# Expert rows scattered to per-expert regions sequence by sequence during the dense layer, in place of one scatter of all rows during the attention stage

**Profiler page.** How to read it: one execution, slowest core, us unless ns; L and a number is a source line. 1 busy time by engine, 2 the same in 40 slices (tenths; PEclk the granted TensorE clock), 3 DMA queues, 4 the chain that set the end, 5 groups by cost and what they waited for, 6 DMA issues and landing times.

```text
span 1084.1 us, 20142 instructions
## 1 busy us (share of the span) xinstructions
PE 1043.3 (96%) x6194; PEld 901.8 (83%) x6194; DVE 773.4 (71%) x1772; ACT 388.9 (36%) x786; POOL 426.6 (39%) x400
## 2 busy tenths in 40 slices
PE   5999999998999999899998999999999999999995
PEld 4899989897999899778776888888888888878774
DVE  5777787887788866876746877777777777754745
ACT  1644463636354625533211232322223232532300
POOL 2853473546264533128874010101001000188876
PEclk9999999999999999899999999999999999999998
DMA  9253565448445726546794265515346241355546
GB/s 301 95 190 126 183 209 195 133 143 234 151 133 177 222 90 216 146 130 195 248 284 165 83 227 179 199 55 193 117 134 200 95 155 53 124 93 83 93 74 145
DMA packets 114147, 169.91 MB, mean 157 GB/s; under 512 B 17152, under 2 KB 87680, under 8 KB 113920
## 3 DMA queue, kind: packets, MB, share of 16 engines
q1 hardware_dynamic: 93696, 121.40, 36.0%
q0 software_dynamic: 20352, 47.23, 15.8%
HBM read 97.46 MB, written 71.14 MB: 156 GB/s over the span
## 4 chain that ended last, share of the span: by engine, by line
PE 68%; issue 10%; POOL 10%; DVE 5%; DMA 5%; ACT 0%; POOLq 0%; SPq 0%; DVEq 0%; ACTq 0%
PE wide L2012 18%; PE wide L566 17%; PE bank L566 12%; PE bank L2012 9%; POOL first_half L1413 3%; PE bank L2037 3%; POOL slot_rows_scratch L1431 3%; DMA slot_rows_scratch<-ring,slot 2%; POOL x_second L1413 2%; PE bank L2005 1%; PE wide L1482 1%; PE bank L678 1%; DMA ring<-xn_scratch 1%; POOL x1b L1413 1%; POOL rsy L1423 1%
## 5 line engine op out<-in xcount | busy, mean ns | idle before, releaser
L2012 PE MATMUL wide<-expert_ring,xsT 128*128 x642 | 172.0, 404 | 2.1 <-DVE xsT L2101 1.3
L2012 PEld LDWEIGHTS wide<-expert_ring,xsT 128*128 128x128 f32 x642 | 114.5, 190 | 22.7 <-issue 2.8
L2070 ACT ACTIVATE gsT<-bank 128x512 fp32r<-128x512 f32 x71 | 42.7, 601 | 241.3 <-PE bank L2037 241.3
L1895 POOL DMA_DIRECT2D expert_ring<-experts_scratch x24 | 17.2, 718 | 261.0 <-DVE slots_h L2119 193.8
L2113 DVE TENSOR_TENSOR slots_h<-wide,expert_bias 128x512 f32<-128x512 f32 x71 | 49.1, 691 | 75.0 <-PE wide L2012 74.8
L1431 POOL DMA_INDIRECT slot_rows_scratch<-ring,slot x64 | 68.4, 1069 | 50.8 <-DVE slot L1840 30.8
L549 POOL TENSOR_TENSOR folded_matrix<-fold,folded_matrix 128x512 fp32r<-128x512 f32 x48 | 64.2, 1343 | 37.1 <-ACT folded_matrix L745 34.2
L546 POOL TENSOR_TENSOR rsa<-vea,half 128x1 f32<-128x1 f32 x32 | 21.7, 680 | 96.3 <-DVE vea L947 95.3
L566 PE MATMUL wide<-xnT,pT 128*128 128x512 f32 (+2 forms) x288 | 59.4, 354 | 0.0
L2012 PEld LDWEIGHTS bank<-expert_ring,gsT 128*128 128x128 f32 x432 | 56.2, 189 | 3.5 <-issue 0.3
L566 PE MATMUL bank<-w,hT 128*128 128x264 f32 x456 | 58.1, 284 | 0.0
(11 more groups left out here) (294 smaller groups left out, 2545.9 us busy)
## 6 DMA issues: line engine op xcount, KB each, us to landing
experts_scratch<-folded_matrix SPq DMA_DIRECT2D x24, 1024.0 KB, 5.0
expert_ring<-experts_scratch POOLq DMA_DIRECT2D x24, 1024.0 KB, 6.1
raw<-in_expert_weights SPq DMA_DIRECT2D x24, 512.0 KB, 7.2
xs_ring<-slot_rows_scratch SPq DMA_DIRECT2D x71, 128.5 KB, 2.1
slot_results_scratch<-ys_ring SPq DMA_DIRECT2D x71, 128.0 KB, 2.1
slot_rows_scratch<-zeros SPq DMA_DIRECT2D x23, 385.5 KB, 7.8
ring<-xn_scratch SPq DMA_DIRECT2D x16, 514.0 KB, 4.6
xn_scratch<-u SPq DMA_DIRECT2D x16, 512.0 KB, 7.5
```

Of the source, the lines that this page charges most:

```text
L1895: pool.dma_start(keep["experts"][:, 1 - slot, :, at].bitcast(F32), scr["experts"][bass.ds(e, 1), :, :, at].rearrange("e p h n -> (e p) h n ...
L2012: ins = mm(o, parts[i], moving, start=(first and q == 0), stop=(last and q == 2))
L2070: return nc.scalar.activation(o, i, ACT.Copy)
```

**Old kernel.**

- Time, median of 3: 1086.86 us (1084.93 to 1087.02)
- Profiled execution: 1085.83 us
- Its span: 1084.1 us
- TensorE matmul busy: 1043.3 us, 96%
- VectorE busy: 773.4 us, 71%
- GpSimd busy: 426.6 us, 39%
- ScalarE busy: 388.9 us, 36%
- DMA: 169.91 MB, 157 GB/s

**Computes.**

```
x = L0_attn_x                                   # 4 sequences x 1024 tokens x 256
xn = layernorm(x)
x = x + attention0(xn) + ffn0(xn)               # causal attention; 256 -> 1024 -> 256
xn = layernorm(x)
x = x + attention1(xn) + moe(xn)

def moe(xn):                                    # 8 experts, 256 -> 512 -> 256, the 2 best of each token
    scores = softmax(xn @ Wg.T)
    w, i = top_k(scores, 2);  w = w / w.sum(-1)
    gates = (one_hot(i, 8) * w[..., None]).sum(1)
    g = silu(lora_in(xn, W1, b1, A1, B1)) * lora_in(xn, W3, b3, A3, B3)
    return einsum('te,ted->td', gates, lora_out(g, W2, b2, A2, B2))
```

**Patch.** There is no longer one packed order of slots that needs all counts. Each expert has a region of 33 tiles in the slot scratch (REGION), and running counts (count_to) go from sequence to sequence. So the slots of a sequence are known when its own router scores are: VectorE (CH:0, CH:1) and TensorE (CN:0) work them out in every turn of the dense layer, and GpSimd scatters the sequence's rows straight from the chip (SC:0 to SC:15), the first eight with the first gate in the last column, then, after VectorE has changed that column (TH), the second eight, during the next sequence's turn. The buffer of rows takes the next input only when both have landed. The double store, the gate stores, the clearing of all slots and the rings are gone; each region's partial tile is cleared by a scatter of zeros (ZR), and the spare tiles by one DMA (CL). Tables (TB) tell which row tile belongs to which slot tile, and SyncE loads each slot tile at an address from a register. Results are still stored packed.

```diff
+REGION = TOKENS // P + 1
+SPARE = SLOTS_T - TOKENS * TOPK // P
+ROWS_T = E * REGION + SPARE
+SLOTS = ROWS_T * P
...
-        AV:2 W1:4 W1:5 TP:3 S:5 FC:1 LT:2 EP:4 SA:2 W1:6 W1:7 TP:4 ST:0+ AV:3 SA:3 ST:1+ FC:2 S:6 EP:5 LT:3
-        AV:4 W2:0 ST:2+ W2:1 TP:5 FC:3 W2:2 EP:6 ST:3+ VA:0+ LT:4 EP:7 W2:3 SA:4 AV:5 X1:0 TP:6 W1:8 S:7 SA:5
-        FC:4 W1:9 LT:5 W1:10 NM:0+ W1:11 AV:6 W1:12 EP:8 TP:7 SA:6 W1:13 W1:14 FC:5 LT:6 EP:9 W1:15 XT:0+
+        AV:2 W1:4 W1:5 TP:3 S:5 FC:1 LT:2 EP:4 TH:0- SA:2 W1:6 W1:7 TP:4 AV:3 SA:3 FC:2 S:6 EP:5 LT:3
+        AV:4 W2:0 W2:1 TP:5 FC:3 W2:2 EP:6 LT:4 EP:7 W2:3 SA:4 AV:5 X1:0 TP:6 W1:8 ST:0+ ST:1+ S:7 ST:2+ SA:5
+        FC:4 W1:9 ST:3+ LT:5 W1:10 VA:0+ W1:11 AV:6 NM:0+ W1:12 EP:8 TP:7 SA:6 W1:13 W1:14 FC:5 LT:6 EP:9 W1:15 XT:0+
         AV:7 EP:10 X1:1 SA:7 FC:6 W2:4 XT:1+ LT:7 EP:11 NM:1+ W2:5 N1:0 VV:0+ VV:1+ PT:0+ N1:1 W2:6 EP:0+ PT:2+ XT:2+
-        X1:2 FC:7 W2:7 TG:0- XT:3+ X1:3 S:0+ VV:2+ VV:3+ S:1+ EP:1+ PT:1+ N1:2 TP:0+ VV:4+ VV:5+ PT:3+ S:2+ AV:0+
-        W1:0+ N1:3 TK:0 SA:0+ TP:1+ S:3+ EP:2+ W1:1+ LT:0+ AV:1+ F1:0 W1:2+ TP:2+ EP:3+ VV:6+ VV:7+ FC:0+ W1:3+ S:4+
+        X1:2 FC:7 W2:7 XT:3+ X1:3 S:0+ VV:2+ VV:3+ S:1+ EP:1+ PT:1+ N1:2 TP:0+ VV:4+ VV:5+ PT:3+ S:2+ AV:0+
+        W1:0+ N1:3 TK:0 CH:0 SA:0+ TP:1+ S:3+ EP:2+ W1:1+ LT:0+ CH:1 AV:1+ TG:0 F1:0 W1:2+ TP:2+ EP:3+ VV:6+ VV:7+ FC:0+ W1:3+ S:4+
...
-        ES:2 SA:1 ES:3 SA:2 FA:4 SA:3 ES:4 ES:5 SA:4 FA:5 ES:6 VA:0+ ES:7 XT:0+ SA:5 SA:6 ES:8 FA:0+ ES:9 X1:0
+        SC:0- SC:1- SC:2- ES:2 SC:3- SC:4- SA:1 SC:5- SC:6- SC:7- ES:3 SA:2 FA:4 SC:8- SC:9- SA:3 SC:10- ES:4 SC:11- ES:5
+        SC:12- SC:13- SA:4 FA:5 SC:14- SC:15- ES:6 ES:7 SA:5 VA:0+ XT:0+ SA:6 ES:8 FA:0+ ES:9 X1:0
         SA:7 X1:1 ES:10 ES:11 X1:2 X1:3 FA:1+ XT:1+ ES:0+ XT:2+ ES:1+ FA:2+ XT:3+ SA:0+ F1:0 FA:3+
     """,
     "sync": """
-        LX:0+ LW:2 LW:3 SM:1 LL:4 LL:5 LW:4 SM:2 CL:0+ SX:0 SM:3 CL:1+ LW:5 LL:0+ CL:2+ CL:3+ SM:4 CL:4+ LW:0+
-        LL:1+ SM:5 SX:1 LL:2+ SN:0 SG:0- LW:1+ SM:0+ LL:3+ CL:5+ SN:1
+        LW:2 LW:3 SM:1 LL:4 LL:5 LX:0+ LW:4 SM:2 SX:0 SM:3 LW:5 LL:0+ SM:4 LW:0+
+        LL:1+ SM:5 SX:1 LL:2+ SN:0 LW:1+ SM:0+ LL:3+ SN:1
     """,
 }
...
-            "xn1": nc.dram_tensor("xn1_scratch", [TOKENS, TOPK, ROW], F32).ap(),
+            "xn1": nc.dram_tensor("xn1_scratch", [TOKENS // 2, DIM], F32).ap(),
             "x2": nc.dram_tensor("x2_scratch", [TOKENS // 2, DIM], F32).ap(),
             "xs": nc.dram_tensor("slot_rows_scratch", [SLOTS, ROW], F32).ap(),
-            "ys": nc.dram_tensor("slot_results_scratch", [SLOTS, DIM], F32).ap(),
+            "ys": nc.dram_tensor("slot_results_scratch", [SLOTS_T * P, DIM], F32).ap(),
...
-                    for h in range(2):
-                        sp.wait_ge(xn1_stored[b % 2][h], 16 * TOPK * (b // 2))
+                    sp.wait_ge(xn1_stored[b - 2], 32)
+                    for k in range(TOPK):
+                        sp.wait_ge(*rows_moved(b - 2, k))
...
-            elif kind == "CL":
-                if m == 0:
-                    sp.wait_ge(zeros_ready, 1)
-                end = min((m + 1) * CLEAR, SLOTS_T)
-                sp.dma_start(scr["xs"].rearrange("(p s) d -> p s d", p=P)[:, m * CLEAR:end, :],
-                             zeros[:].unsqueeze(1).to_broadcast([P, end - m * CLEAR, ROW])).then_inc(cleared, 16)
...
-            elif kind == "SN":
+            elif kind == "SN" and b < 2:
                 rows_of = slice(4 * n, 4 * n + 4)
                 sp.wait_ge(xn1_ready, TPB * b + 4 * n + 4)
-                for k in range(TOPK):
-                    sp.dma_start(xn1_b[OF[b]][:, rows_of, k, 0:DIM], xb[:, b % 2, rows_of, 0:DIM]).then_inc(xn1_stored[b % 2][n], 16)
-            elif kind == "SG":
-                sp.wait_ge(gates_ready, b + 1)
-                for k in range(TOPK):
-                    sp.dma_start(xn1_b[OF[b]][:, :, k, DIM:ROW], keep["gates"][:, k, tiles_of(b)].unsqueeze(2),
-                                 allow_slow_non_contiguous=True).then_inc(gates_stored, 16)
+                sp.dma_start(xn1_b[b][:, rows_of, :], xb[:, b % 2, rows_of, 0:DIM]).then_inc(xn1_stored[b], 16)
         return unit
...
+            for scatter in scatters:
+                pool.wait_ge(*scatter)
...
+            elif kind == "SC":
+                k, t = n // TPB, n % TPB
+                if k == 0:
+                    pool.wait_ge(slots_ready, b + 1)
+                    pool.wait_ge(gates_ready, b + 1)
+                else:
+                    pool.wait_ge(gates_turned, b + 1)
+                pool.wait_ge(xn1_ready, TPB * (b + 1))
+                nc.gpsimd.indirect_dma_start(
+                    out=scr["xs"], in_=xb[:, b % 2, t, 0:ROW], in_offset=None, bounds_check=SLOTS - 1,
+                    out_offset=bass.IndirectOffsetOnAxis(ap=keep["slot"][:, k, TPB * OF[b] + t:TPB * OF[b] + t + 1], axis=0)
+                    ).then_inc(moved[b % 2][k], 16)
...
+            elif kind == "CN":
+                pe.wait_ge(chain_in, 64)
+                pe.wait_ge(chosen_ready, b + 1)
+                o, done = g_free(u)
+                moving = both[:].rearrange("p t e -> p (t e)")
+                mm(o[:, 0:TPB * E], before_rows[:], moving, start=True, stop=True)
+                mm(o[:, TPB * E:2 * TPB * E], ones[:], moving, start=True, stop=True).then_inc(done, 1)
...
+            elif kind == "CH" and n == 0:
+                if b == 0:
+                    dve.wait_ge(chain_in, 64)
+                every = keep["iota8"][:].unsqueeze(1).to_broadcast([P, TPB, E])
+                for k in range(TOPK):
+                    last = tt(chosen[:, k], idx[:, k, :].unsqueeze(2).to_broadcast([P, TPB, E]), every, ALU.is_equal)
+                own(last)
+                tt(both[:], chosen[:, 0], chosen[:, 1], ALU.add).then_inc(chosen_ready, 1)
+            elif kind == "CH":
+                o, count_to = g_full(u[:1] + ("CN", 0)), keep["count_to"]
+                within, tile_sum = (o[:, i * TPB * E:(i + 1) * TPB * E].rearrange("p (t e) -> p t e", e=E) for i in range(2))
+                nc.vector.tensor_copy(upto[:, 0, 0, :], count_to[:])
+                own(nc.vector.tensor_copy(upto[:, 0, 1:, :], tile_sum[:, 0:TPB - 1, :]))
+                for j in range(3):
+                    k, step = j % 2, 1 << j
+                    nc.vector.tensor_copy(upto[:, 1 - k, 0:step, :], upto[:, k, 0:step, :])
+                    own(tt(upto[:, 1 - k, step:, :], upto[:, k, step:, :], upto[:, k, 0:TPB - step, :], ALU.add))
+                tt(count_to[:], upto[:, 1, TPB - 1, :], tile_sum[:, TPB - 1, :], ALU.add)
+                tt(both[:], upto[:, 1], within, ALU.add).then_inc(taken_g((b, "CN", 0))[0], 1)
+                hold(dve, v_held, *taken_g((b, "CN", 0)))
+                for k in range(TOPK):
+                    last = tt(chosen[:, k], chosen[:, k], both[:], ALU.mult)
+                own(last)
+                for k in range(TOPK):
+                    last = nc.vector.reduce_sum(slotf[:, k, :], chosen[:, k], AX.X)
+                own(last)
+                nc.vector.tensor_copy(keep["slot"][:, :, tiles_of(b)], slotf[:]).then_inc(slots_ready, 1)
             elif kind == "TG":
-                g0, g1 = (keep["gates"][:, k, tiles_of(b)] for k in range(TOPK))
                 dve.wait_ge(ed_ready, b + 1)
-                ts(g1, ed[:], 1.0, None, ALU.add).then_inc(g_step, 1)
+                ts(gate1[:], ed[:], 1.0, None, ALU.add).then_inc(g_step, 1)
                 hold(dve, v_held, g_step, 2 * b + 1)
-                nc.vector.reciprocal(g0, g1).then_inc(g_step, 1)
+                nc.vector.reciprocal(x[:, :, DIM], gate1[:]).then_inc(g_step, 1)
                 hold(dve, v_held, g_step, 2 * b + 2)
-                tt(g1, g0, ed[:], ALU.mult).then_inc(gates_ready, 1)
+                tt(gate1[:], x[:, :, DIM], ed[:], ALU.mult).then_inc(gates_ready, 1)
+            elif kind == "TH":
+                hold(dve, v_held, gates_ready, b + 1)
+                hold(dve, v_held, *rows_moved(b, 0))
+                nc.vector.tensor_copy(x[:, :, DIM], gate1[:]).then_inc(gates_turned, 1)
         return unit
-    def stored(engine, b):
...
-        SC:0 SC:1 SC:2 SC:3 SC:4 SC:5 SC:6 SC:7 SC:8 SC:9 SC:10 LE:0 YS:1 SC:11 SC:12 SC:13 SC:14 SC:15
-        SC:16 YS:3 SC:17 LE:1 SC:18 SC:19 LE:2 SC:20 SC:21 YS:5 SC:22 SC:23 YS:7 SC:24 SC:25 SC:26 SC:27
-        SC:28 SC:29 SC:30 SC:31 YS:9 YS:11 YS:13 YS:15
+        ZR:0 ZR:1 ZR:2 ZR:3 ZR:4 ZR:5 ZR:6 ZR:7 LE:0 LE:1 LE:2 YS:1 YS:3 YS:5 YS:7 YS:9 YS:11 YS:13 YS:15
     """,
     "sync": """
-        LC:0 LC:1 LC:3 LX:0 LC:2 RG:0 RG:1 RG:2 RG:3 RG:4 RG:5 RG:6 RG:7 RG:8 RG:9 RG:10 RG:11 RG:12 SX:0 RG:13 SX:1 RG:14 LX:1 RG:15 SX:2
+        LC:0 LC:1 LC:3 LX:0 LC:2 CL:0 SX:0 SX:1 LX:1 SX:2
         SX:3
     """,
...
 TURN = {
     "tensor": """
-        UT:0 FC:7@3 W2:7@3 BP:0 BP:1 UT:1 UT:2 BP:2 UT:3
+        UT:0 FC:7@3 W2:7@3 BP:0 BP:1 UT:1 CN:0@3 UT:2 BP:2 UT:3
     """,
     "scalar": """
```

(142 more changed lines are left out.)

153 lines of the change are left out of this document (74 added, 79 removed).

**After the run.** New time over old: 1.0723, so slower.

The kernel with the change takes 1166.02 us (median of 9; 1159.95 to 1167.26), the kernel before 1086.69 us (median of 10). The ratio is 1.0723, with a 95% interval from 1.0699 to 1.0746: 79 us slower. The forecast was 1082 us.

The account below looks back on a forecast made before the run. The prediction took TensorE to bound the kernel nearly everywhere. Its terms, -4 - 1 - 1 + 1.5, came to about -4.5 us, or 1082 us, with a range of 1074 to 1094 us.

Parts of the forecast that it names:

- TensorE bounds the kernel: Nearly everywhere: TensorE is busy 99 to 100 us of a 102 us dense turn, so savings count only where TensorE waits.
- The start of the experts: With no scatters there, 4 of TensorE's 5 us of idle time go, and 1 us of slow clock.
- The start of the second attention: Around 440 to 480 us TensorE lacks 3.5 us; a shorter VectorE slot chain, despite the hold, gains 1 us at most.
- Each of three dense turns: Added scatters on GpSimd (20 us) and short VectorE steps (3 us) cost TensorE only 0.5 us a turn.
- The strongest way to the other side: VectorE's hold and GpSimd's late powers stall TensorE 3 to 4 us every turn and at the attention's start: about 1094 us.

**Why the prediction was wrong.**

**The main cause is a buffer that is held too long.** The kernel slowed from 1086.7 to 1166.0 us. The change scatters a sequence's rows from the same buffer into which the next but one sequence is loaded, and spreads the sixteen scatters through the following turn, the last behind work that itself waits. The load of the next sequence was issued 4 and 6 us after a lora product near the turn's end (159.86 and 264.84 us) before, and 56 us after the same product with the change (216.84 and 346.14 us). VectorE then waited 12.6 us for its data, a ready store stood 16 us behind the load in SyncE's queue, and TensorE was idle for 14 us in each of two turns. With the same scatters fed from another tile, so that the load needed not wait, the kernel took 1133.1 us: 33 of the 79 us. With the last two scatters only moved ahead in GpSimd's list it took 1147.0 us; with no scatters in the dense turns, but the load still waiting for their places in the list, 1136.5 us; with that wait gone too, 1112.3 us.

**The rest** is bounded by the same runs. With the load free, taking the dense turns' scatters away as well brings 1133.1 down to 1112.3 us: 21 us for the scatters on GpSimd's queue and VectorE's hold, that is its wait until the first eight scatters of a sequence have landed, ahead of changing the gate column. How these 21 us part was not settled: with the hold alone gone the kernel took 1151.0 us, 15 us less, but with the load free, the hold gone and TensorE's product for the running counts moved two units later it took 1127.8 us, only 5 us under the free load. The last 25 us, 1112.3 against 1087.2 us, stay with no scatter in the dense turns. In that trace the dense layer still takes 14 us more than before, the start of the second attention, where the last sequence's scatters stay, 12 us more, and the 71 expert tiles 2 us more. TensorE is idle in that run for 2.6 us ahead of the counts' product in each of three turns and for 1.8, 3.5 and 1.8 us just behind it, and for 3.7 and 7.7 us in the attention. No run took the counting chain itself out, so its share of the 25 us is read from these gaps and not shown.

Point by point:

- *TensorE bounds the kernel, so DMA saved is worth nothing by itself.* Nothing contradicts it, but it was not tested by itself: the change moved 22 MB less and took 79 us more, and no run saved the traffic alone.
- *The start of the experts gains 5 us, since GpSimd's last scatters delay VectorE and so the first slot tile.* Wrong: this stretch changed by 0.4 us, from 104.6 to 104.3 us between the first product with lkT and the first slot tile, and the gaps behind it stayed (2.58 and 1.26 us became 2.07 and 1.00 us). The 13.5 us of waits for the power were real but lay in VectorE's slack; by the traces what put the split late was VectorE's own list, 10.1 us of sums and normalisations ahead of it, of which 0.61 us was a wait for GpSimd. The slow clock stayed as well: the granted clock in the 15 us from 654 us is 0.77, where it was 0.89 in the 15 us from 580 us before, and 18 products took 7.21 us instead of 5.96 us.
- *The start of the second attention gains 1 us.* Wrong in sign: it lost 10.4 us. TensorE waits 3.75 us there ahead of the counts' product and 7.28 us for v, behind VectorE's hold for the last sequence's first eight scatters. The hold was named, but taken to be paid for by the shorter slot chain. Leaving it out gave nothing back, though: the time from the first bias product to the first slot tile was 154.7 us without it and 154.0 us with it (144.0 us before). ScalarE, which changes the rows in the same buffer, then waited 9.39 us for the last scatters to land, and TensorE 6.55 us behind it. So it is the row buffer, held by the scatters, that is waited for here as well; no run freed it for the last sequence.
- *Each of three dense turns loses 0.5 us.* This is the step that failed: the dense layer lost 65 us instead of 1.5 us. The two turns that load another sequence went from 103.2 to 129.4 us on average, some fifty times the charge, and 12 us came ahead of them and behind them. The sum weighed busy times, 20 us on GpSimd's 50 and 3 us on VectorE's 76, against what the engines had free. It left out the lines of the diff in which SyncE's load waits for both groups of scatters, and what stands behind that load in its queue.
- *The strongest way to the other side: the hold and late powers cost 3 to 4 us a turn, 1094 us.* The mechanism was there at this size: TensorE was idle for 3.5 to 3.7 us for hT behind the hold, and with the hold left out a turn took 3.5 to 3.7 us less. But the larger one was not seen, and so 1166 us lay far outside the range of 1074 to 1094 us.

**What to carry to other kernels.**

When a change makes a second consumer read a buffer later, find every transfer that refills this buffer and everything queued behind it; busy time on the consumer's engine says nothing about that cost. A unit in a fixed list delivers when the list comes to it: with no scatter issued in the dense turns, the places of the scatters in the list still cost 24 us (1136.5 against 1112.3 us). And a wait seen on an engine that is not the bottleneck is a gain only if the bottleneck's own wait ends with it: here VectorE's 13.5 us of waits for GpSimd went, and the stretch got 0.4 us shorter.

**What was not expected of the hardware.**

After a pause of 14 us TensorE came back slowly: the granted clock is 0.50 from 229.90 to 233.00 us, the lower of its two levels (1.2 of 2.4 GHz), and six products took 2.93 us instead of 1.67 us. Busy time in two windows of the kernel with the change (window, length, busy us of TensorE, weight loads, VectorE, ScalarE and GpSimd, then the granted clock, the DMA share and GB/s):

```profile
216.00:229.90 13.90, 0.01 (x1) 0.02 (x1) 4.68 (x13) 2.37 (x5) 1.66 (x2) 0.65 0.68 229
229.90:233.00 3.10, 3.10 (x8) 2.52 (x9) 2.95 (x5) 3.10 (x7) 1.82 (x2) 0.50 0.35 137
```

A difference of 128x8 elements took VectorE 1.26 us in a dense turn, and 0.16 us at the start of the attention, where GpSimd was idle. VectorE's rows, and then GpSimd's of the dense turn:

```profile
278.92 1.26 DVE L1033 TENSOR_TENSOR diff<-top 128x8 f32<-128x8 f32 x1
...
506.58 0.16 DVE L1033 TENSOR_TENSOR diff<-top 128x8 f32<-128x8 f32 x1
```

```profile
278.70 1.44 POOL L531 TENSOR_TENSOR lora_parts<-lora,lora_parts 32x512 fp32r<-32x512 f32 x1 [0.18 <-POOL lora_parts L528]
```

VectorE's slow step and GpSimd's sum ran side by side. The Trainium skill, SBUF — State Buffer, section "Who interferes with whom", says that a VectorE instruction with two SBUF inputs contends with a GpSimd instruction that reads SBUF; the pair of rows agrees, but no run here took the GpSimd instruction away. This step stood in the dense turns before the change too, at 1.26 us twice and 0.16 us once. Of the counting steps that the change put there only the first two were dearer than in the attention, the comparisons (0.89 instead of 0.35 us) and their sum (0.53 instead of 0.23 us).
